# Part weights w3 of a routed mixture-of-experts stage: read from DRAM by SyncE in place of copies on VectorE

## What was changed

w3 of parts 1 to 3 is read from DRAM by SyncE, three DMAs per block into the same buffers. For the first block ScalarE copies w1 and w2 of part 1 and VectorE those of parts 2 and 3, ahead of the last shared addition. All eight tiles of the end are added on VectorE.

```diff
+FIRST_ACT = (1,)
+FIRST_DVE = (2, 3)
-POOL_ADDS = (1, 4)
...
+            def fetch_w3(i):          # SyncE, behind the loads of res
+                if i == 0:
+                    sp.wait_ge(experts_ready, 1)
+                    sp.wait_ge(tokens_found, 1)
+                if i == 1:
+                    sp.wait_ge(y_ready, B)
+                if i >= 2:
+                    sp.wait_ge(rt_out, i - 1)
+                for x in range(1, PARTS):
+                    n = i * PARTS + x
+                    e = sp.value_load(expert_i[0:1, n:n + 1], min_val=0, max_val=NE - 1)
+                    sp.dma_start(part_w3[i % 2][x][:, :], w3[1:NE + 1][bass.ds(e, 1), :, 0:E].rearrange("o p n -> p (o n)")
+                                 ).then_inc(w3_fetched[i % 2], 16)
+            for i in range(NB):
+                fetch_w3(i)
...
-                pe.wait_ge(w3_copied, i + 1)
+                pe.wait_ge(w3_fetched[i % 2], 16 * (PARTS - 1) * (i // 2 + 1))
...
-                for x in COPY_ACT:
+                for x in COPY_ACT if i > 0 else FIRST_ACT:
...
-            act.wait_ge(gate_found, 1)
-            for b in POOL_ADDS:       # ScalarE scales, GpSimd adds
...
-            for b in range(TPH, B):   # VectorE
-                shared_added(b)
-            link(nc.vector.tensor_tensor(own, chosen, r1 ..., ALU.mult))
-            nc.vector.reduce_sum(rank_gate, sums_e, AX_X).then_inc(gate_found, 1)
...
-            routed_weights(0)
+            for b in range(TPH, B - 1):
+                shared_added(b)
+            routed_weights(0)
+            shared_added(B - 1)
+            link(nc.vector.tensor_tensor(own, chosen, r1 ..., ALU.mult))
+            link(nc.vector.reduce_sum(rank_gate, sums_e, AX_X))
...
             for i in range(NB):
                 if i > 0:
                     routed_ht_copy(i - 1)
                 if i + 1 < NB:
                     routed_weights(i + 1)
-                routed_w3(i)
...
             for b in range(B):
-                if b not in POOL_ADDS:
-                    add_routed(b)
+                add_routed(b)
```

More of the change, by code:

```diff
@@ L407, in build @@
         w_copied_dve = sem("w_copied_dve")
-        w3_copied = sem("w3_copied")
+        w3_fetched = [sem(f"w3_fetched{i}") for i in range(2)]
         rows_hot = sem("rows_hot")
@@ L421, in build @@
         routed_added = sem("routed_added")
[L422 to L425, removed]
         stored = sem("stored")
@@ L566, in _ @@
             for b in range(B):
[L568 to L571, removed]
+                sp.wait_ge(routed_added, b + 1)
                 sp.dma_start(out[:, b, :], acc[:, b, :]).then_inc(stored, 16)
@@ L836, in routed_inner @@
                     pe.wait_ge(rt_h, i - 1)
-                pe.wait_ge(w_copied_act, len(COPY_ACT) * (i + 1))
-                if COPY_DVE:
-                    pe.wait_ge(w_copied_dve, len(COPY_DVE) * (i + 1))
+                pe.wait_ge(w_copied_act, len(FIRST_ACT) + len(COPY_ACT) * i)
+                pe.wait_ge(w_copied_dve, len(FIRST_DVE) + len(COPY_DVE) * i)
                 own = res[:, bass.ds(e, 1), 0:2 * C * P].rearrange("p o (a c n) -> p (o a) c n", a=2, c=C)
@@ L1122, in _ @@
                 nc.scalar.dma_start(gather_y[:, B + b, :], y_dram[first:first + P, :]).then_inc(y_gathered[b], 16)
-            act.wait_ge(gate_found, 1)
-            for b in POOL_ADDS:
[L1125 to L1129, removed]
         @block.gpsimd
@@ L1317, in _ @@
                 send_rows(i)
[L1319 to L1327, removed]
         @block.vector
@@ L1610, in _, with routed_weights @@
                                            op0=ALU.mult, op1=ALU.add).then_inc(rows_ready, 1)
-            for b in range(TPH, B):
+            def routed_weights(i):
+                if i == 0:
+                    dve.wait_ge(experts_ready, 1)
+                    dve.wait_ge(res_loaded, NE * 32)
+                    dve.wait_ge(h2_ready, 4)
+                if i == 1:
+                    dve.wait_ge(y_ready, B)
+                if i >= 2:
+                    dve.wait_ge(rt_inner, i - 1)
+                for x in COPY_DVE if i > 0 else FIRST_DVE:
+                    n = i * PARTS + x
+                    e = dve.value_load(expert_i[0:1, n:n + 1], min_val=0, max_val=NE - 1)
+                    nc.vector.tensor_copy(part_w[i % 2][x][:, :, :, :].rearrange("p a c n -> p (a c n)"),
+                                          res[:, bass.ds(e, 1), 0:2 * C * P].rearrange("p o n -> p (o n)")).then_inc(w_copied_dve, 1)
+            for b in range(TPH, B - 1):
                 shared_added(b)
+            routed_weights(0)
+            shared_added(B - 1)
             link(nc.vector.tensor_tensor(own, chosen[:, :, :, :], r1[:, :, :].unsqueeze(1).to_broadcast([P, TOP, B, NE]), ALU.mult))
-            nc.vector.reduce_sum(rank_gate[:, :], sums_e[:, :, :], AX_X).then_inc(gate_found, 1)
-            dve.wait_ge(gate_found, 1)
+            link(nc.vector.reduce_sum(rank_gate[:, :], sums_e[:, :, :], AX_X))
             def routed_ht_copy(i):
```

## The program it belongs to

```python
def _L0_ffn_ref(x, router_w, router_b, router_bias, ew1, eb1, ew2, eb2, ew3, eb3, sw1, sb1, sw2, sb2, sw3, sb3):
    ...
    _, idx = jax.lax.top_k(masked, K)                      # K = 2
    vals = jnp.take_along_axis(scores, idx, axis=1)
    gate = jnp.zeros((T, E)).at[jnp.arange(T)[:, None], idx].add(vals)
    def step(y, p):
        w1, b1, w2, b2, w3, b3, ge = p
        h = jax.nn.silu(xt @ w1 + b1) * (xt @ w2 + b2)     # 512 -> 128
        return y + ge[:, None] * (h @ w3 + b3), None       # 128 -> 512
    y, _ = jax.lax.scan(step, jnp.zeros_like(xt), (ew1, eb1, ew2, eb2, ew3, eb3, gate.T))
    z = jax.nn.silu(xt @ sw1 + sb1) * (xt @ sw2 + sb2) @ sw3 + sb3
    return (y + z).reshape(shape)
```

## The kernel as it stood

| | |
|---|---|
| time, median of 3 runs | 801.82 us (801.54 to 802.01) |
| profiled execution, its own time | 802.63 us |
| span of its profile | 800.8 us |
| TensorE, VectorE, ScalarE, GpSimd busy | 91%, 77%, 41%, 37% |
| stage 694 to 772 us: TensorE, VectorE, ScalarE, GpSimd busy | 74.0, 54.1, 50.2, 37.5 of 78 us |
| same stage: granted clock, DMA engines' busy share, rate | 1.00, 0.33, 110 GB/s |
| end, 783 to 801 us: VectorE, ScalarE, GpSimd busy | 11.2, 2.7, 6.0 of 18 us |
| same stretch: DMA engines' busy share, rate | 0.91, 338 GB/s |

### One profiled run, no edit

One profiled execution on the slowest core, in us unless ns is written; L12 is line 12 of the kernel. 1 busy time (PEld: TensorE's weight loads), 2 busy tenths in 40 slices (PEclk: granted clock), 3 DMA queues, 4 the chain that ended last, 5 costly groups with the idle time before them and its releaser, 6 DMA issues.

```text
span 800.8 us, 12829 instructions
## 1 busy us (share of the span) xinstructions
PE 729.0 (91%) x4355; PEld 583.1 (73%) x4355; DVE 617.6 (77%) x1051; ACT 329.2 (41%) x887; POOL 298.8 (37%) x294
## 2 busy tenths in 40 slices
PE   2989999999999999999999999999998997899960
PEld 2867887888788878878887888788786766444430
DVE  6789877976888698778868886987798769566655
ACT  2634434342444344344425442443325442566731
POOL 3674234322533252353225332523413314155432
PEclk9999999999999999999999999999999999999995
DMA  9121021002101010210021010102009423233328
GB/s 357 53 88 45 1 79 36 18 1 79 52 0 59 20 52 0 79 45 7 0 79 52 0 70 9 52 0 43 1 21 381 169 92 127 84 121 120 107 94 314
DMA packets 20971, 60.23 MB, mean 75 GB/s; under 512 B 5139, under 2 KB 5267, under 8 KB 18502
## 3 DMA queue, kind: packets, MB, share of 16 engines
q1 hardware_dynamic: 16582, 47.17, 16.2%
q0 software_dynamic: 3200, 10.49, 3.9%
q10 hardware_dynamic: 1152, 2.10, 0.7%
HBM read 50.31 MB, written 9.44 MB: 75 GB/s over the span
## 4 chain that ended last, share of the span: by engine, by line
PE 59%; DVE 24%; issue 5%; ACT 3%; DVEq 3%; POOL 2%; DMA 2%; ACTq 0%; POOLq 0%
PE bank_ps L579 16%; PE bank_ps L581 16%; PE bank_ps L580 16%; PE bank_ps L683 4%; PE bank_ps L691 3%; ACT sb_probs L987 2%; DVE sb_probs L1407 2%; DVE sb_part_w L1658 2%; DVE sb_rope_b L1378 2%; DVE sb_rope_b L1377 2%; DVE sb_capped L1386 2%; DVEq L1657 2%; DVE sb_rope_a L1376 2%; DVE sb_neg_max L1391 1%; DVE sb_routed_y L1627 1%
## 5 line engine op out<-in xcount | busy, mean ns | idle before, releaser
L987 ACT ACTIVATE sb_probs<-sb_capped,sb_neg_max 128x128 f32<-128x128 f32 x256 | 99.9, 392 | 94.1 <-DVE sb_neg_max L1391 94.1
L1167 POOL TENSOR_TENSOR sb_q_t<-sb_rope_a,sb_rope_b 128x512 f32<-128x512 f32 x64 | 82.7, 1292 | 114.1 <-DVE sb_rope_b L1378 114.1
L579 PE MATMUL bank_ps<-sb_act_hi,sb_wq_lo 128*128 128x512 f32 x256 | 103.6, 405 | 0.3 <-DVE sb_rope_b L1378 0.3
L579 PE MATMUL bank_ps<-sb_wo_hi,sb_o_lo 128*128 128x512 f32 x256 | 101.6, 397 | 2.3 <-DVE sb_o_lo L1419 2.2
L581 PE MATMUL bank_ps<-sb_act_hi,sb_wq_hi 128*128 128x512 f32 x256 | 100.3, 392 | 0.0
L581 PE MATMUL bank_ps<-sb_wo_hi,sb_o_hi 128*128 128x512 f32 x256 | 99.8, 390 | 0.0
L580 PE MATMUL bank_ps<-sb_act_lo,sb_wq_hi 128*128 128x512 f32 x256 | 99.7, 390 | 0.0
L580 PE MATMUL bank_ps<-sb_wo_lo,sb_o_hi 128*128 128x512 f32 x256 | 99.7, 389 | 0.0
L995 ACT CAST sb_o_hi<-bank_ps 128x512 fp32r<-128x512 f32 x64 | 37.6, 588 | 116.4 <-PE bank_ps L581 116.3
L1134 POOL TENSOR_TENSOR sb_wq_lo<-sb_wq_raw,sb_wq_hi 128x512 fp32r<-128x512 f32 x32 | 41.3, 1293 | 102.4 <-ACT sb_wq_hi L918 102.4
L980 ACT CAST sb_probs_hi<-bank_ps 128x512 fp32r<-128x512 f32 x64 | 37.6, 588 | 98.2 <-PE bank_ps L691 98.2
(11 more groups left out here) (242 smaller groups left out, 1649.1 us busy)
## 6 DMA issues: line engine op xcount, KB each, us to landing
sb_wq_raw<-wq SPq DMA_DIRECT2D x8, 1024.0 KB, 4.8
sb_wo_raw<-wo SPq DMA_DIRECT2D x8, 1024.0 KB, 4.8
sb_res<-w SPq DMA_DIRECT2D x16, 512.0 KB, 6.5
sb_wkv_raw<-wkv SPq DMA_DIRECT2D x8, 512.0 KB, 5.6
sb_res<-w SPq DMA_DIRECT2D x16, 256.0 KB, 6.9
sb_acc<-x SPq DMA_DIRECT2D x2, 1024.0 KB, 8.9
rows_scratch<-sb_q_t SPq DMA_DIRECT2D x8, 256.0 KB, 4.6
sb_gather_y<-y_scratch SPq DMA_DIRECT2D x8, 256.0 KB, 6.5
```

Of the source, the lines that this page charges most:

```text
L579: pe.matmul(out_ap, st_lo, mv_hi, start=first, stop=False)
L987: ins = nc.scalar.activation(probs[:, s % 2, j, :], capped[:, s % 2, j, :], ACT.Exp, bias=neg_max[:, s % 2, j:j + 1], scale=1.0, accum_out ...
L1167: nc.gpsimd.tensor_tensor(dst, rope_a[:, part, :], rope_b[:, part, :], ALU.add).then_inc(roped, 1)
```

## Forecast, written ahead of the run

VectorE was taken to bound the routed stage narrowly, with TensorE the limit once its wait is gone. Gains of 5 (routed steps), 2 (first block) and 0.8 us (tail) sum to 7.8 us: 801.8 to 794.0 us, range 790.0 to 799.0.

## On the chip

Slower: a run takes 0.54% more time than it did.

| | before | after |
|---|---|---|
| time, median | 802.15 us (801.54 to 803.89, 20 runs) | 807.32 us (801.59 to 812.26, 20 runs) |
| ratio | | 1.0054, 95% interval 1.0035 to 1.0074 |
| profiled execution, its own time and span | 802.63 and 800.8 us | 804.18 and 802.4 us |

The account below looks back on a forecast made before the run.

Parts of the forecast that it names:

- VectorE sets the pace only just: Routed stage: VectorE limits the 4.29 us block narrowly; TensorE otherwise runs nearly without gaps and is the next limit.
- a wait of 0.3 to 0.4 us per block: Routed stage: TensorE's wait for VectorE, the most that removing three copies can give; 8.1 us over 694 to 772.
- the three loads of a block fit "narrowly": Routed stage, SyncE queue: three 256 KB loads per block, needed some 7 us after their fetch may start, just fit.
- 5 us of the gain remain: Routed stage: the added loads eat part of the 8.1 us wait that could be gained, leaving 5 us.
- The way named for a slower result: Routed stage: loads land 2.5 us late, costing 14 us less 2.8 us at both ends, 813 us; slower had chance 0.10.
- First block, 2 us gained: Start of routed stage: one ScalarE copy less and VectorE's two moved earlier shorten TensorE's 3.08 us wait by about 2 us.
- The end, 0.8 us gained: Tail: additions on VectorE alone run shorter than beside GpSimd's, but four more are added; about 0.8 us gained.

## Looking back

### Why the prediction was wrong

Forecast were 794.0 us, 790 to 799, faster with 0.86; measured were 807.32 us, slower. The main cause: TensorE waits for w3, which now lands too late. In the traced execution (804.18 us) it waited 13.1 us in ten of twenty blocks for loads that two sets of buffers let start too late. With four sets of buffers for w3, and nothing else altered, no such wait was left and the kernel took 792.4 us (ratio to before 0.9877, 0.9854 to 0.9899). Below, a step is the time from VectorE's copy of one block's output to its copy of the next's, and a load has landed when all of it has arrived in its buffer.

- That VectorE sets the pace only just, and that taking its copies away can give at most a wait of 0.3 to 0.4 us per block: right. Without waits for w3 (four sets of buffers, or loads that run but are not waited for) a step took 3.84 to 3.86 us on average, against 4.20 before: 6.5 to 6.7 us over the 19 steps.
- That the three loads of a block fit "narrowly" into some 7 us, so that 5 us of the gain remain: this step failed. The time allowed was right, 6.7 us. The time needed was taken as three issues and a landing between 4.2 us (a store) and 6.3 us (a load in a burst), and no sum was made of them. Three issues in a row on SyncE, each a register read and a load at a register's address, took some 1.1 us apiece. In the six late loads on the chain of work that ended last, the third load left 2.9 to 4.1 us after the buffers came free, took another 3.3 to 6.8 us to land, and so landed after 7.1 to 10.6 us. With such issues even the shorter landing that was at hand, 4.2 us, makes 7.5 us, above the time allowed. A late landing then showed in full in a step: 6.98 us in place of 3.87 us in one of them. In place of 5 us gained, the 19 steps of the traced execution lost 7.2 us. Whether a faster issue or a faster landing alone would have been enough was not tried.
- The way named for a slower result, loads that land late, is what happened, at a smaller size: loads 2.5 us late were assumed, which lengthen each of 17 steps by half of that less the 0.4 us gained (813 us); in the traced execution TensorE waited in ten blocks, 1.3 us on average. Its chance, 0.10, was too low for a load whose sum did not close.
- The Trainium skill gives a line for the time of a transfer, in "DMA: Bandwidth & Descriptors", section Anatomy of one DMA: a fixed 2.0 us and the bytes at 436 GB/s, fitted on another issuing path. For 256 KB that is 2.6 us, an estimate from that page; the landings here, 3.3 to 6.8 us, do not agree, under a busy share of 0.87. The same page's section Latency and other measured facts says that the fixed part grows with memory load; in this direction the traces agree, as far as the DMA engines' busy share stands for that load: GpSimd's gathers of the same 256 KB landed in 3.4 us (median) before, at a share of 0.33, and in 5.1 us after, at 0.87.
- First block, 2 us gained by copying its weights earlier: right for TensorE's start, short for the first output. In the kernel after, the first inner products began 3.2 us earlier (685.94 in place of 689.12 us), 2.0 us without the 1.2 us that were there already ahead of the routed experts; counted in the same way, the first output copy came 3.6 us earlier. The earlier start alone gave nothing: with VectorE copying w3 again and the first block's reordering kept, the kernel took 801.6 us, no measurable difference from before, since TensorE began 2.2 us earlier and then waited 2.2 us for VectorE, busy with three w3 copies.
- The end, 0.8 us gained: 0.8 us in the kernel after, but 0.1 us with VectorE copying w3 again and also with four sets of buffers, so it is mostly not the change's. The additions did get shorter without GpSimd's beside them, 6.03 us for six before against 8.84 us for twelve after, but the DMA engines' share is 0.91 there before and after; that they set the end is argued, not tried.

What else could have been the cause: that the loads hold up the rest of the kernel is refuted but for some 0.1 us a step, since with the loads running and TensorE not waiting for them a step took 3.86 us (795.8 us in all). That the DMA engines are too slow for the bytes is refuted by the four sets: the same loads passed at 328 GB/s from 700 to 755 us, at a busy share of 0.97, no wait for them was left, and SyncE itself waited for free buffers. In "Trainium Kernel Development and Optimization", section Best Practices, the Trainium skill asks for double buffering to overlap DMA with compute; this case had two sets and agrees only in half: with two the kernel took 807.3 us, with four 792.4 us.

### What to carry to other kernels

When a copy becomes a load, make the sum for one load before counting the gain: from the event that frees the buffer, all issues in a row, then the landing under the traffic that the kernel will have, against the steps until it is read. The number of buffer sets follows from that sum, and two is not always enough: here 7.1 to 10.6 us stood against the 6.7 us that two sets leave at steps of 3.9 us. Where a stage's two limits lie close together, as VectorE's and TensorE's here (steps of 4.2 and 3.85 us), the prize is their difference only, and a single late transfer can cost several blocks' worth of it.

### What the runs showed of the hardware that was not expected

Three DMAs of SyncE with an address from a register took some 1.1 us each to issue, and so the last of them left 2.9 to 4.1 us after the buffers came free. Waiting for such loads also made the time uncertain: the runs scattered over 10.7 us (20 runs), against 1.0 us with four sets of buffers (4 runs) and 2.4 us before (20 runs).

One of the long waits cost more than itself. In the kernel after, TensorE waited 2.3 us for w3 up to 752.01 us, and in the next stretches the granted clock is below 1.00 (length, busy time and count of TensorE, its weight loads, VectorE, ScalarE and GpSimd, then granted clock, DMA share and GB/s):

```profile
706.00:712.00 6.00, 4.88 (x70) 2.51 (x70) 1.95 (x4) 2.75 (x4) 1.59 (x4) 1.00 0.83 268
...
742.00:748.00 6.00, 5.22 (x75) 2.98 (x75) 2.91 (x6) 3.29 (x5) 3.30 (x5) 1.00 0.94 272
748.00:754.00 6.00, 3.70 (x46) 1.53 (x39) 1.01 (x3) 2.22 (x4) 2.27 (x3) 0.84 1.00 318
754.00:760.00 6.00, 6.00 (x75) 3.39 (x79) 2.92 (x7) 3.59 (x6) 0.29 (x1) 0.88 0.58 164
```

From 752 to 754 us alone it was 0.52, the lower of the clock's two levels (1.2 in place of 2.4 GHz). The output products after that wait took 1.92 us, those at 741.04 took 1.11 us: about 0.8 us more. But a wait of 2.7 us up to 706.09 us was followed by a granted clock of 1.00 (first row), so not every such wait lowers it; what made the difference is not shown.
